# Expert stage of a hybrid picture kernel: token normalisation moved from GpSimd to ScalarE, and the next batch's preparation moved earlier in the round

## Chip, cores and metric

The kernel runs on one core of one Trainium2 chip. The metric is the device time of one execution in microseconds (us); lower is better. Of TensorE the profile shows the matmuls (PE) and the weight loads (PEld); DVE is VectorE, ACT is ScalarE, POOL is GpSimd, SP is the queue engine that starts most DMAs.

## What is computed

A picture tensor of 8 batches, 128 channels and 32 x 32 pixels goes through self-attention, then a Mamba block, then a mixture of 8 experts of which each token uses the best two. Everything is float32. The change touches the last part only:

```
t = t + _L1_ffn_ref(_ln_t(t), router_w, w1, b1, w2, b2)

def _ln_t(v, eps=1e-05):                     # per token, over its 128 channels
    return (v - mean(v)) / sqrt(var(v) + eps)

def _moe(tokens, router_w, w1, b1, w2, b2):  # tokens: 8 x 1024 rows of 128
    probs = softmax(tokens @ router_w.T)     # 8 experts
    rw, re = top_k(probs, 2);  rw = rw / max(rw.sum(-1), 1e-12)
    combine = zeros(N, 8) with rw at the two places re
    out = tokens
    for e in range(8):
        h = gelu(tokens @ w1[e] + b1[e], approximate=False)
        out = out + combine[:, e:e + 1] * (h @ w2[e] + b2[e])
    return out
```

## The kernel before

Every engine has its own program, written out by hand; the engines meet at semaphores. An instruction that waits blocks all that stand behind it on its engine. The stages are attention, Mamba scan (`scan`) and experts (`experts`), each a loop over the 8 batches.

**A round of the expert stage** is one batch b: 16 steps n, expert n // 2 on half n % 2 of the batch's 1024 tokens. In step n TensorE does the second product of n (`second`, L1042, four products of 128 columns, each in two passes) and then the first product of n + 2 (`expert`, which calls `split`, L792 to L794, three products of 512 columns that together keep float32 accuracy). Steps 14 and 15 already do first products 0 and 1 of batch b + 1. ScalarE applies the GELU of each first product (`gelu`, L1394) into one of two buffers `hid`. VectorE adds each second product, times the token's gate, into the sum `acc` (L1991, four instructions of 128 columns for each k = n). The second products go to PSUM banks 3, 6 and 7 in turn, n = 15 to bank 6; each waits for the sum of the step that used its bank before (`e_added`), which for n = 15 is the sum of n = 13.

**Beside this the same round prepares batch b + 1.** The parts stand at fixed steps:

- VectorE, `scores` (L1888), behind the sums of the k named: `statistics` (k = 0, the per-token variances, L1900 to L1906), `low` (k = 7, the low part of the turned tokens), `largest` (k = 9, the two best logits), `places` (k = 10), `softmax` (k = 12), `weights` (k = 13, the gates, ends at L1952), `turned` (k = 15, a cast of the turned gates, L1958). `biases` adds the gated second biases into `acc` (L1971) behind k = 0 of the batch's own round.
- GpSimd: `norm` (L602) makes the scale and shift of each token from the variances (L605 to L609), `token_norm` (L619) normalises into `un` with two instructions of 128 x 1024 (L625, L628), `start_sum` (L611) starts `acc` with residual plus normalised tokens (L616).
- TensorE: `turn_tokens` (n = 7, eight transposes, L1054), `logits` (n = 9, sixteen small products), `turn_weights` (n = 15, one transpose of the gates, L1073, for which it waits for `weights`), `second_biases` (n = 0 of the batch's own round, four products of 512 columns, L1083, behind `turned`), `turn_out` (n = 2, transposes of the finished sum of batch b - 1, L1093).
- ScalarE: `token_high` (behind gelu 9, copies the turned tokens, L1382), `gate_exponentials` (behind gelu 11, L1387, which needs another function table and so two table loads), `store` (behind gelu 4, copies the turned sum out, L1401). ScalarE also has a `token_norm` (L1368, eight instructions of 128 x 128 at L1375), which before is used for batch 0 only, in the last part of the scan.

`turn_tokens`, `second_biases` and `turn_out` all write the same two PSUM banks, `lo_banks`, so their order with the readers (`token_high`, `low`, `biases`, `store`) is fixed by waits.

Of the kernel before, what the change touches and what calls it, by code (L numbers as in the profile page):

```python
# [12 lines left out]
P = 128  # L13
# [3 lines left out]
def hybrid_kernel(nc, x, x_tok, wqk, bqk, wv, bv_rows, wo2, bo, ident, fold, group_mean,  # L17
# [37 lines left out]
    with ExitStack() as ctx:  # L55
# [3 lines left out]
        def sem(name):  # L59
            return ctx.enter_context(nc.semaphore(name))  # L60
# [217 lines left out]
        e_scaled = sem("e_scaled")  # L278
# [213 lines left out]
        def _(pool):  # L492
# [126 lines left out]
            def token_norm(b):  # L619

                pool.wait_ge(e_turned, b)
                pool.wait_ge(e_sum_started, b)
                pool.wait_ge(e_shift_ready, 2 * b + 2)
                xb = X[:, b, :].rearrange("p (t c) -> p t c", c=P)
                nc.gpsimd.tensor_tensor(un[:], xb, ers[:].rearrange("p (t o) -> p t o", o=1).to_broadcast([P, NT, P]),  # L625
                                        ALU.mult).then_inc(e_scaled, 1)
                pool.wait_ge(e_scaled, b)
                nc.gpsimd.tensor_tensor(un[:], un[:], enb[:].rearrange("p (t o) -> p t o", o=1).to_broadcast([P, NT, P]),  # L628
                                        ALU.add).then_inc(e_normed, 1)

            def experts(b, u, first, last):
                if not last:
                    norm(b + 1, 1 - u)
                    token_norm(b + 1)
                    start_sum(b + 1, 1 - u)
# [16 lines left out]
        def _(pe):  # L652
# [423 lines left out]
            def second_biases(b):  # L1076

                pe.wait_ge(e_gates_copied, b + 1)
                if b > 0:
                    pe.wait_ge(e_low_ready, b + 1)  # L1080
                for h in range(2):
                    for part in range(2):
                        last = nc.tensor.matmul(lo_banks[:, h, :], comb_t[:], b2_s[:, part, h * BANK:(h + 1) * BANK],  # L1083
                                                start=(part == 0), stop=(part == 1))
                last.then_inc(e_bias_product, 1)

            def turn_out(b, u):

                pe.wait_ge(e_added, 2 * NE * b + 2 * NE)
                if b < B - 1:  # L1090
                    pe.wait_ge(e_bias_added, b + 2)
                for t in range(NT):
                    done = nc.tensor.transpose(cols(lo_banks, t, P), acc[u][:, t, :], id_f[:])  # L1093
                done.then_inc(e_sum_turned, 1)

            def experts(b, u, first, last):
                for n in range(2 * NE):
                    second(b, n, first)
                    if n + 2 < 2 * NE:
                        expert(b, u, n + 2)  # L1100
                    elif not last:
                        expert(b + 1, 1 - u, n + 2 - 2 * NE)
                    if n == 0 and not first:
                        second_biases(b)
                    if n == 2 and not first:
                        turn_out(b - 1, 1 - u)
                    if not last:
                        if n == 7:
                            turn_tokens(b + 1)
                        if n == 9:  # L1110
                            logits(b + 1, 1 - u)
                        if n == 15:
                            turn_weights(b + 1, 1 - u)

# [50 lines left out]
        def _(act):  # L1165
# [237 lines left out]
            def experts(b, u, first, last):  # L1403
                for n in range(2, 2 * NE):
                    gelu(b, n)
                    if n == 4 and not first:
                        store(b - 1, 1 - u)
                    if not last:
                        if n == 9:
                            token_high(b + 1, 1 - u)  # L1410
                        if n == 11:
                            gate_exponentials(b + 1)
# [43 lines left out]
        def _(dve):  # L1456
# [377 lines left out]
            def scan(b, u, first, last):  # L1834
                parts = []
                if last:

                    statistics, low, largest, places, softmax, weights, turned = scores(0, 0)
                    parts = [(statistics, (), 1.5), (split_weights, (), 3.5), (low, (), 3.5), (largest, (), 4.5),
                             (places, (), 4.5), (softmax, (), 5.5), (weights, (), 5.5), (turned, (), 6.5),  # L1840
                             (biases, (0, 0), 7.5)]
# [46 lines left out]
            def scores(b, u):  # L1888
# [73 lines left out]
                return statistics, low, largest, places, softmax, weights, turned  # L1962

            def biases(b, u):

                dve.wait_ge(e_sum_started, b + 1)
                if b > 0:
                    dve.wait_ge(e_added, 2 * NE * b + 1)
                dve.wait_ge(e_bias_product, b + 1)
                sums = two(acc[u][:].rearrange("p t c -> p (t c)"))  # L1970
                ins = nc.vector.tensor_tensor(sums, lo_banks, sums, ALU.add)  # L1971
                ins.then_inc(e_bias_added, 1)
                if b > 0:
                    dve.wait_ge(e_bias_added, b + 1)

            def experts(b, u, first, last):

                parts = dict(zip((0, 7, 9, 10, 12, 13, 15), scores(b + 1, 1 - u))) if not last else {}
                dve.wait_ge(e_gates_ready, b + 1)
                dve.wait_ge(e_sum_started, b + 1)  # L1980
                if first:
                    dve.wait_ge(e_bias_added, 1)
                for k in range(2 * NE):
# [11 lines left out]
                    if k == 0 and not first:  # L1995
                        biases(b, u)
# [121 lines left out]
```

## Time and profile before

| what | value |
|---|---|
| time, median of 3 runs | 998.47 us (997.85 to 998.96) |
| profiled execution, its time | 997.85 us |
| its span, first to last instruction | 996.1 us |
| mean granted TensorE clock | 0.937 |
| expert stage, first second product to the end | 745.1 to 996.1 us |

The time of an execution is 1.75 us longer than the span of its instructions. Seven of the eight rounds carry the preparation of a next batch; their bias products start at 776.23, 807.64, 839.01, 870.64, 902.07, 933.50 and 965.13 us, so a round takes 31.4 to 31.6 us. All rows below are of the round from 805.78 us, batch 2, except where the line ahead says otherwise.

### The profile page before, as it was taken

The numbers are of one execution on the slowest core, as the hardware profiler recorded it, in microseconds if no ns is written. First come the engines' busy times: TensorE is split into PE (matmuls) and PEld (weight loads), VectorE is DVE, ScalarE is ACT, GpSimd is POOL, SyncE is SP. The second block draws the span as 40 slices with busy tenths as digits, with TensorE's granted clock in tenths as the row PEclk, the third lists the DMA queues.
The fourth block names the chain that finished last, engine by engine and source line by source line (L and its number), as shares of the span: only waits on it lengthen the run. The fifth ranks groups of instructions, "written<-read, shape, count | busy, mean of one in ns | idle before, by whom it ended". The sixth has DMA issues, their size and how long they took to land.

```text
span 996.1 us, 19583 instructions
## 1 busy us (share of the span) xinstructions
PE 879.3 (88%) x7534; PEld 687.1 (69%) x7534; DVE 742.0 (74%) x1959; ACT 503.0 (51%) x740; POOL 277.6 (28%) x264
## 2 busy tenths in 40 slices
PE   3788999999989788979899797979779999999997
PEld 2556656655666676767677685857558888888887
DVE  2767678767867668696858777776868898888985
ACT  1525455545577564747464646454315445554453
POOL 0025111011000534252524252427613330233200
PEclk9879999999999788899988898989999999999999
DMA  5531001101101230303030303032000000000001
GB/s 145 182 137 23 1 22 22 22 1 22 22 1 36 38 74 2 74 1 74 1 74 1 75 1 75 2 74 65 2 1 1 23 22 9 14 23 22 22 2 43
DMA packets 30892, 36.13 MB, mean 36 GB/s; under 512 B 4560, under 2 KB 24912, under 8 KB 30800
## 3 DMA queue, kind: packets, MB, share of 16 engines
q1 hardware_dynamic: 29648, 30.68, 12.6%
q10 hardware_dynamic: 1152, 4.19, 1.2%
q8 instruction: 61, 1.00, 0.4%
q14 instruction: 31, 0.25, 0.1%
HBM read 21.50 MB, written 4.98 MB: 27 GB/s over the span
## 4 chain that ended last, share of the span: by engine, by line
PE 61%; DVE 27%; issue 5%; ACT 4%; POOL 2%; SPq 0%; DMA 0%; DVEq 0%; ACTq 0%; POOLq 0%
PE ps L1042 7%; PE ps L713 6%; DVE cacc L1707 5%; DVE acc L1991 4%; PE ps L964 4%; PE ps L700 4%; PE ps L792 3%; PE ps L794 3%; PE ps L793 3%; PE ps L667 3%; PE ps L672 2%; PE ps L955 2%; PE ps L689 2%; DVE dcy L1799 2%; PE ps L948 2%
## 5 line engine op out<-in xcount | busy, mean ns | idle before, releaser
L1991 DVE SCALAR_TENSOR_TENSOR acc<-ps,comb,acc 128x128 f32<-128x128 f32 x512 | 139.9, 342 | 16.5 <-PE ps L1042 15.6
L1042 PEld LDWEIGHTS ps<-w_f,hid 128*128 128x128 f32 x1024 | 130.6, 191 | 19.9 <-ACT hid L1394 8.3
L1394 ACT ACTIVATE hid<-ps,b_f 128x512 f32<-128x512 f32 x128 | 87.2, 687 | 112.3 <-PE ps L794 112.2
L1042 PE MATMUL ps<-w_f,hid 128*128 128x128 f32 x1024 | 136.8, 277 | 5.7 <-ACT hid L1394 4.8
L570 POOL TENSOR_TENSOR srs<-sve,neg_half 128x1 f32<-128x1 f32 x64 | 50.9, 795 | 214.8 <-DVE gram L1816 214.8
L1564 DVE TENSOR_REDUCE nmax<-ps 128x1 f32<-128x1024 f32 x64 | 78.1, 1220 | 30.6 <-PE ps L672 30.3
L1707 DVE SCALAR_TENSOR_TENSOR cacc<-ps,cw,cacc 128x1023 f32<-128x1023 f32 (+5 forms) x72 | 91.8, 1275 | 10.8 <-ACT cacc L1266 9.9
L1335 ACT ACTIVATE dcy<-ps 128x1024 f32<-128x1024 f32 x64 | 65.1, 1017 | 55.9 <-PE ps L915 55.8
L1182 ACT ACTIVATE probs<-ps,nmax 128x1024 f32<-128x1024 f32 x64 | 71.3, 1114 | 38.8 <-DVE nmax L1564 35.8
L1799 DVE SCALAR_TENSOR_TENSOR dcy<-dcy,g_sb 128x1024 f32<-128x1024 f32 x64 | 86.1, 1345 | 0.1
L700 PEld LDWEIGHTS ps<-id_f,probs 128*128 128x128 f32 x512 | 59.8, 144 | 33.2 <-issue 23.5
L964 PE MATMUL ps<-y_w 128*128 128x256 f32 x256 | 76.7, 428 | 4.9 <-DVE X L1826 4.4
L700 PE MATMUL ps<-id_f,probs 128*128 128x128 f32 x512 | 69.7, 279 | 8.8 <-ACT pt L1188 6.7
L1188 ACT ACTIVATE pt<-ps 128x512 f32<-128x512 f32 x64 | 38.1, 595 | 77.1 <-PE ps L700 76.7
L1859 DVE TENSOR_TENSOR y_w<-ps,zs 128x256 f32<-128x256 f32 x64 | 27.0, 422 | 65.0 <-PE ps L955 51.1
L518 POOL TENSOR_TENSOR rs<-bve,neg_half 128x16 f32<-128x16 f32 x8 | 23.2, 2903 | 166.0 <-DVE bve L1612 166.0
L964 PEld LDWEIGHTS ps<-y_w 128*128 128x128 f32 x256 | 53.5, 215 | 17.9 <-DVE X L1826 4.4
L1569 DVE COPY pt<-ps 128x512 f32<-128x512 f32 x64 | 43.8, 685 | 27.7 <-PE ps L700 27.5
L713 PE MATMUL ps<-pt,v_f 128*64 128x512 f32 x256 | 63.9, 613 | 0.0
L792 PE MATMUL ps<-uh,w_h 128*128 128x512 f32 x128 | 61.1, 477 | 0.0
L1266 ACT ACTIVATE cacc<-ps,cb,cw 128x1024 f32<-128x1024 f32 x24 | 28.9, 1205 | 52.6 <-PE ps L794 52.5
L915 PE MATMUL ps<-rhs_c,lhs_c 128*128 128x512 f32 x128 | 48.5, 463 | 7.3 <-ACT dcy L1335 7.3
(214 smaller groups left out, 1909.2 us busy)
## 6 DMA issues: line engine op xcount, KB each, us to landing
c_dec<-exp_dram SPq DMA_DIRECT2D x32, 256.0 KB, 5.2
xc<-in_x SPq DMA_DIRECT2D x8, 512.0 KB, 3.6
q_b<-q_a SPq DMA_DIRECT2D x16, 256.0 KB, 2.8
X<-in_x_tok ACTq DMA_DIRECT2D x8, 512.0 KB, 5.4
c_rep<-cacc SPq DMA_DIRECT2D x32, 128.0 KB, 3.3
out<-o_ch SPq DMA_DIRECT2D x8, 512.0 KB, 2.6
w_f<-in_w SPq DMA_DIRECT2D x2, 512.0 KB, 3.7
cst_f<-in_sel_rows SPq DMA_DIRECT2D x1, 512.0 KB, 4.5
```

What stands on the lines that cost most here:

```text
L700: last = nc.tensor.transpose(T[:, h, k * P:(k + 1) * P], probs[:, j % 2, (4 * h + k) * P:(4 * h + k + 1) * P], id_f[:])
L713: last = nc.tensor.matmul(O[e * DV:(e + 1) * DV, h, :], v_f[u][:, k, :], pt[:, k, h * BANK:(h + 1) * BANK], start=(quarter == 0), stop=(qu ...
L792: nc.tensor.matmul(o, lhs[0], rhs[0], start=True, stop=False)
L964: last = nc.tensor.matmul(ps[:, 6 + n % 2, DI:BANK].rearrange("p (k t) -> p k t", k=2), y_w[:, g, k, :], y_w[:, g, k:5:4 - k, :], start=(g ...
L1042: last = nc.tensor.matmul(ps[:, Y_BANKS[n], t * P:(t + 1) * P], hid[n % 2][:, t * P:(t + 1) * P], w2_f[:, e, :], start=True, stop=True)
L1182: nc.scalar.activation(probs[:, j % 2, :].rearrange("p (a n) -> p a n", a=2), S[j % 2], ACT.Exp, bias=nmax[:, j:j + 1], accum_out=rsum[u][ ...
L1335: nc.scalar.activation(dcy[n % 3][:].rearrange("p (a h) t -> p a (h t)", a=2), ps[:, 4:6, :], ACT.Exp).then_inc(m_decay_ready, 1)
L1394: nc.scalar.activation(hid[n % 2][:], ps[:, 4 + n % 2, :], ACT.Gelu, bias=b1_f[:, n // 2:n // 2 + 1]).then_inc(e_hidden_ready, 1)
L1564: nc.vector.tensor_reduce(nmax[:, j:j + 1], S[j % 2], AX_XY, ALU.max, negate=True).then_inc(max_ready, 1)
L1707: ins = nc.vector.scalar_tensor_tensor(cacc[b % 3][0:rows, g, k:N], banks[:, 0:N - k], cw[0:rows, g, DCONV - 1 - k:DCONV - k], cacc[b % 3] ...
L1799: nc.vector.scalar_tensor_tensor(mix[n % 3][:], dcy[n % 3][:], 1.0, g_sb[u][:, c:c + 1, :].to_broadcast([P, NH, P]), ALU.min, ALU.mult).th ...
L1991: done = nc.vector.scalar_tensor_tensor(acc[u][:, tt, :], ps[:, bank, t * P:(t + 1) * P], comb[u][:, tt, e:e + 1], acc[u][:, tt, :], ALU.m ...
```

## The change

- The two GpSimd instructions of `token_norm` are gone; batches 1 to 7 use ScalarE's `token_norm`, behind gelu 5. The semaphore between the two is gone with them.
- The parts for batch b + 1 stand earlier: on VectorE at k = 0, 5, 7, 8, 10, 11, 12 instead of 0, 7, 9, 10, 12, 13, 15; on TensorE `turn_tokens` at n = 5 instead of 7, `logits` at 7 instead of 9, `turn_weights` at 12 instead of 15; on ScalarE `token_high` behind gelu 7 instead of 9, `gate_exponentials` behind 9 instead of 11.
- `second_biases` and `biases` of batch b + 1 stand in round b, at n = 13 and k = 13, instead of at the start of round b + 1. Two waits around them are dropped.
- `turn_out` stands at n = 1 instead of 2 and `store` behind gelu 3 instead of 4.

```diff
--- before.py
+++ after.py
@@ -275,7 +275,6 @@
         e_var_ready = sem("e_var_ready")
         e_rstd_ready = sem("e_rstd_ready")
         e_shift_ready = sem("e_shift_ready")
-        e_scaled = sem("e_scaled")
         e_normed = sem("e_normed")
         e_sum_started = sem("e_sum_started")
         e_turned = sem("e_turned")
@@ -616,22 +615,9 @@
                 nc.gpsimd.tensor_tensor(acc[u][:].rearrange("p t c -> p (t c)"), X[:, b, :],
                                         un[:].rearrange("p t c -> p (t c)"), ALU.add).then_inc(e_sum_started, 1)
 
-            def token_norm(b):
-
-                pool.wait_ge(e_turned, b)
-                pool.wait_ge(e_sum_started, b)
-                pool.wait_ge(e_shift_ready, 2 * b + 2)
-                xb = X[:, b, :].rearrange("p (t c) -> p t c", c=P)
-                nc.gpsimd.tensor_tensor(un[:], xb, ers[:].rearrange("p (t o) -> p t o", o=1).to_broadcast([P, NT, P]),
-                                        ALU.mult).then_inc(e_scaled, 1)
-                pool.wait_ge(e_scaled, b)
-                nc.gpsimd.tensor_tensor(un[:], un[:], enb[:].rearrange("p (t o) -> p t o", o=1).to_broadcast([P, NT, P]),
-                                        ALU.add).then_inc(e_normed, 1)
-
             def experts(b, u, first, last):
                 if not last:
                     norm(b + 1, 1 - u)
-                    token_norm(b + 1)
                     start_sum(b + 1, 1 - u)
 
             attended(pool, attend)
@@ -1076,8 +1062,6 @@
             def second_biases(b):
 
                 pe.wait_ge(e_gates_copied, b + 1)
-                if b > 0:
-                    pe.wait_ge(e_low_ready, b + 1)
                 for h in range(2):
                     for part in range(2):
                         last = nc.tensor.matmul(lo_banks[:, h, :], comb_t[:], b2_s[:, part, h * BANK:(h + 1) * BANK],
@@ -1087,7 +1071,7 @@
             def turn_out(b, u):
 
                 pe.wait_ge(e_added, 2 * NE * b + 2 * NE)
-                if b < B - 1:
+                if not isinstance(b, int) or b < B - 1:
                     pe.wait_ge(e_bias_added, b + 2)
                 for t in range(NT):
                     done = nc.tensor.transpose(cols(lo_banks, t, P), acc[u][:, t, :], id_f[:])
@@ -1100,17 +1084,17 @@
                         expert(b, u, n + 2)
                     elif not last:
                         expert(b + 1, 1 - u, n + 2 - 2 * NE)
-                    if n == 0 and not first:
-                        second_biases(b)
-                    if n == 2 and not first:
+                    if n == 1 and not first:
                         turn_out(b - 1, 1 - u)
                     if not last:
+                        if n == 5:
+                            turn_tokens(b + 1)
                         if n == 7:
-                            turn_tokens(b + 1)
-                        if n == 9:
                             logits(b + 1, 1 - u)
-                        if n == 15:
+                        if n == 12:
                             turn_weights(b + 1, 1 - u)
+                        if n == 13:
+                            second_biases(b + 1)
 
             pe.wait_ge(attn_weights_loaded, 16 * 9)
             group_means(0)
@@ -1403,12 +1387,14 @@
             def experts(b, u, first, last):
                 for n in range(2, 2 * NE):
                     gelu(b, n)
-                    if n == 4 and not first:
+                    if n == 3 and not first:
                         store(b - 1, 1 - u)
                     if not last:
+                        if n == 5:
+                            token_norm(b + 1)
+                        if n == 7:
+                            token_high(b + 1, 1 - u)
                         if n == 9:
-                            token_high(b + 1, 1 - u)
-                        if n == 11:
                             gate_exponentials(b + 1)
                 if not last:
                     gelu(b + 1, 0)
@@ -1835,10 +1821,10 @@
                 parts = []
                 if last:
 
-                    statistics, low, largest, places, softmax, weights, turned = scores(0, 0)
+                    statistics, low, largest, places, softmax, weights, turned, biases = scores(0, 0)
                     parts = [(statistics, (), 1.5), (split_weights, (), 3.5), (low, (), 3.5), (largest, (), 4.5),
                              (places, (), 4.5), (softmax, (), 5.5), (weights, (), 5.5), (turned, (), 6.5),
-                             (biases, (0, 0), 7.5)]
+                             (biases, (), 7.5)]
                 for c in range(NT):
                     n = NT * b + c
                     if first:
@@ -1959,27 +1945,20 @@
 
                     assert n[0] == EXPERT_STEPS, n
 
-                return statistics, low, largest, places, softmax, weights, turned
-
-            def biases(b, u):
-
-                dve.wait_ge(e_sum_started, b + 1)
-                if b > 0:
-                    dve.wait_ge(e_added, 2 * NE * b + 1)
-                dve.wait_ge(e_bias_product, b + 1)
-                sums = two(acc[u][:].rearrange("p t c -> p (t c)"))
-                ins = nc.vector.tensor_tensor(sums, lo_banks, sums, ALU.add)
-                ins.then_inc(e_bias_added, 1)
-                if b > 0:
-                    dve.wait_ge(e_bias_added, b + 1)
+                def biases():
+
+                    dve.wait_ge(e_sum_started, b + 1)
+                    dve.wait_ge(e_bias_product, b + 1)
+                    sums = two(acc[u][:].rearrange("p t c -> p (t c)"))
+                    nc.vector.tensor_tensor(sums, lo_banks, sums, ALU.add).then_inc(e_bias_added, 1)
+
+                return statistics, low, largest, places, softmax, weights, turned, biases
 
             def experts(b, u, first, last):
 
-                parts = dict(zip((0, 7, 9, 10, 12, 13, 15), scores(b + 1, 1 - u))) if not last else {}
+                parts = dict(zip((0, 5, 7, 8, 10, 11, 12, 13), scores(b + 1, 1 - u))) if not last else {}
+                dve.wait_ge(e_bias_added, b + 1)
                 dve.wait_ge(e_gates_ready, b + 1)
-                dve.wait_ge(e_sum_started, b + 1)
-                if first:
-                    dve.wait_ge(e_bias_added, 1)
                 for k in range(2 * NE):
                     e, h = k // 2, k % 2
                     dve.wait_ge(e_second_product, 2 * NE * b + k + 1)
@@ -1992,8 +1971,6 @@
                                                               comb[u][:, tt, e:e + 1], acc[u][:, tt, :],
                                                               ALU.mult, ALU.add)
                     done.then_inc(e_added, 1)
-                    if k == 0 and not first:
-                        biases(b, u)
                     if k in parts:
                         parts[k]()
 
```

No instruction of TensorE or VectorE is added or removed. On ScalarE, one round before, from the store of the last batch on (`hid` is the GELU's output, `uh` the high part of the turned tokens, `tex` the exponentials):

```order
L1401 ACTIVATE o_ch<-ps 128x1024
L1394 ACTIVATE hid<-ps,b_f 128x512 x5
L1382 ACTIVATE uh<-ps 128x1024
L1394 ACTIVATE hid<-ps,b_f 128x512 x2
L1387 ACT_TABLE_LOAD
L1387 ACTIVATE tex<-tsh 128x64
L1394 ACT_TABLE_LOAD
L1394 ACTIVATE hid<-ps,b_f 128x512 x9
```

and the same stretch now:

```order
L1385 ACTIVATE o_ch<-ps 128x1024
L1378 ACTIVATE hid<-ps,b_f 128x512 x2
L1359 ACTIVATE un<-X,enb,ers 128x128 x8
L1378 ACTIVATE hid<-ps,b_f 128x512 x2
L1366 ACTIVATE uh<-ps 128x1024
L1378 ACTIVATE hid<-ps,b_f 128x512 x2
L1371 ACT_TABLE_LOAD
L1371 ACTIVATE tex<-tsh 128x64
L1378 ACT_TABLE_LOAD
L1378 ACTIVATE hid<-ps,b_f 128x512 x10
```

The normalisation is eight instructions between two GELUs, with no table load of its own; the copy and the exponentials stand two GELUs earlier.

On TensorE, before, from the end of step 15 into the next round: the gate transpose (L1073), second product and first product of step 0, then the bias products (L1083):

```order
L794 MATMUL ps<-uh,w_l 128x512
L1073 MATMUL ps<-id_f,comb_s 128x128
L1042 MATMUL ps<-w_f,hid 128x128 x4
L792 MATMUL ps<-uh,w_h 128x512
L793 MATMUL ps<-ul,w_h 128x512
L794 MATMUL ps<-uh,w_l 128x512
L1083 MATMUL ps<-b_s,comb_t 128x512 x4
```

Now, the end of step 12 and step 13:

```order
L780 MATMUL ps<-uh,w_l 128x512
L1059 MATMUL ps<-id_f,comb_s 128x128
L1028 MATMUL ps<-w_f,hid 128x128 x4
L778 MATMUL ps<-uh,w_h 128x512
L779 MATMUL ps<-ul,w_h 128x512
L780 MATMUL ps<-uh,w_l 128x512
L1067 MATMUL ps<-b_s,comb_t 128x512 x4
```

The pieces are the same; between the last product of the logits and the gate transpose there were six steps (n = 10 to 15) and are now five (n = 8 to 12).

On VectorE, before, from the last instruction of the gates (`comb_s`) to the statistics (k = 14 and 15, cast, k = 0, bias addition, statistics):

```order
L1952 TENSOR_TENSOR comb_s<-comb,comb_h 128x64
L1991 SCALAR_TENSOR_TENSOR acc<-ps,comb,acc 128x128 x8
L1958 CAST comb_t<-ps 128x128
L1991 SCALAR_TENSOR_TENSOR acc<-ps,comb,acc 128x128 x4
L1971 TENSOR_TENSOR acc<-ps,acc 128x1024
L1900 BN_STATS est<-X 128x6 x8
```

Now (k = 12, cast, k = 13, bias addition, then k = 14, 15 and 0, statistics):

```order
L1938 TENSOR_TENSOR comb_s<-comb,comb_h 128x64
L1970 SCALAR_TENSOR_TENSOR acc<-ps,comb,acc 128x128 x4
L1944 CAST comb_t<-ps 128x128
L1970 SCALAR_TENSOR_TENSOR acc<-ps,comb,acc 128x128 x4
L1953 TENSOR_TENSOR acc<-ps,acc 128x1024
L1970 SCALAR_TENSOR_TENSOR acc<-ps,comb,acc 128x128 x12
L1886 BN_STATS est<-X 128x6 x8
```

The cast comes one set of sums behind the gates instead of two, and the bias addition is no longer ahead of the statistics.

## Rows read from the trace of the kernel before

**Rows 1.** The page's busy time of each engine: us, share, instructions.

```profile
PE 879.3 (88%) x7534; PEld 687.1 (69%) x7534; DVE 742.0 (74%) x1959; ACT 503.0 (51%) x740; POOL 277.6 (28%) x264
```

**Rows 2.** Stretches, one round: busy PE, PEld, DVE, ACT, POOL, clock, DMA.

```profile
805.70:837.10 31.40, 30.78 (x215) 27.37 (x214) 27.24 (x127) 15.77 (x21) 8.21 (x6) 1.00 0.05 18
```

**Rows 3.** Table of waits, expert stage: us in total, times, longest.

```profile
PEld ps L1083 <- DVE comb_t L1958: 3.7, 7, 0.6
```

**Rows 4.** Timeline of TensorE, one round: start, length, line, operation, idle before.

```profile
805.78 1.05 PE L1042 MATMUL ps<-w_f,hid 128*128 128x128 f32 x8
...
807.64 1.20 PE L1083 MATMUL ps<-b_s,comb_t 128*128 128x512 f32 x4
808.68 1.05 PE L1042 MATMUL ps<-w_f,hid 128*128 128x128 f32 x8
...
819.08 1.05 PE L1042 MATMUL ps<-w_f,hid 128*128 128x128 f32 x8
...
820.66 1.03 PE L1054 MATMUL ps<-id_f,un 128*128 128x128 f32 x8
821.53 1.06 PE L1042 MATMUL ps<-w_f,hid 128*128 128x128 f32 x8
...
824.70 0.17 PE L1065 MATMUL ps<-rw_s,uh 128*128 128x16 f32 x1
...
826.40 1.14 PE L1042 MATMUL ps<-w_f,hid 128*128 128x128 f32 x8
...
828.08 1.05 PE L1042 MATMUL ps<-w_f,hid 128*128 128x128 f32 x8
...
830.27 1.16 PE L1042 MATMUL ps<-w_f,hid 128*128 128x128 f32 x8 [0.44 <-ACT hid L1394]
...
833.56 1.05 PE L1042 MATMUL ps<-w_f,hid 128*128 128x128 f32 x8
...
835.38 1.13 PE L1042 MATMUL ps<-w_f,hid 128*128 128x128 f32 x8
...
837.05 0.27 PE L1073 MATMUL ps<-id_f,comb_s 128*128 128x128 f32 x1
```

**Rows 5.** Timeline of ScalarE, same round.

```profile
820.86 0.69 ACT L1394 ACTIVATE hid<-ps,b_f 128x512 f32<-128x512 f32 x1 [0.90 <-PE ps L794]
821.73 1.02 ACT L1382 ACTIVATE uh<-ps 128x1024 fp32r<-128x1024 f32 x1 [0.18 <-PE ps L1054]
...
827.96 0.26 ACT L1387 ACTIVATE tex<-tsh 128x64 f32<-128x64 f32 x1 [1.07 <-DVE tsh L1922]
```

**Rows 6.** Timeline, batch 0's normalisation on ScalarE and its transposes, last scan round.

```profile
712.81 3.19 ACT L1375 ACTIVATE un<-X,enb,ers 128x128 f32<-128x128 f32 x8 [4.96 <-POOL enb L609]
...
716.14 1.56 PE L1054 MATMUL ps<-id_f,un 128*128 128x128 f32 x8 [2.00 <-ACT un L1375]
```

**Rows 7.** Timeline of VectorE, the round of rows 4.

```profile
807.30 0.28 DVE L1958 CAST comb_t<-ps 128x128 fp32r<-128x128 f32 x1
...
812.70 0.17 DVE L1906 TENSOR_SCALAR eve<-emv 128x8 f32<-128x8 f32 x1
...
822.79 1.23 DVE L1910 TENSOR_TENSOR ul<-ps,uh 128x1024 fp32r<-128x1024 f32 x1 [1.50 <-ACT uh L1382]
...
826.59 0.29 DVE L1916 TENSOR_REDUCE lg<-ps 128x64 f32<-128x128 f32 x1 [0.50 <-PE ps L1066]
...
836.46 0.23 DVE L1952 TENSOR_TENSOR comb_s<-comb,comb_h 128x64 f32<-128x64 f32 x1
```

**Rows 8.** Timeline of GpSimd, same round: first normalising instruction.

```profile
815.32 1.90 POOL L625 TENSOR_TENSOR un<-X,ers 128x1024 f32<-128x1024 f32 x1 [0.17 <-POOL enb L609]
```

**Rows 9.** Stretches in the last scan round, and TensorE's timeline there.

```profile
716.00:720.00 4.00, 3.86 (x14) 3.40 (x15) 3.97 (x4) 2.85 (x3) 3.92 (x3) 0.57 0.00 0
728.00:730.00 2.00, 0.99 (x5) 0.89 (x6) 1.93 (x8) 0.00 (x0) 0.43 (x1) 1.00 0.00 0
...
729.01 1.13 PE L964 MATMUL ps<-y_w 128*128 128x256 f32 x4 [1.62 <-DVE X L1826]
```

## Prediction

> **What bounds the kernel now.** The change touches only the expert stage, so I read that stage and not the whole span. TensorE is busy 88% of the span [rows 1]. In one round of the stage, the stretch from 805.70 to 837.10 us, it is busy 30.78 of 31.40 us at a granted clock of 1.00, while VectorE has 27.2, ScalarE 15.8 and GpSimd 8.2 [rows 2]. So TensorE sets the pace, and what counts is every place where it waits. ScalarE and GpSimd have room on average, but a free share does not help an instruction that sits in the wrong place of a queue. The table of waits of the stage names one that the change touches: the bias products (L1083) wait 7 times for the turned gates, 3.7 us in all [rows 3]. The timeline of TensorE gives the frame [rows 4]: one step (second product n, then first product n+2) takes 1.58 us, as from 819.08 to 820.66; the eight transposes of the tokens take 0.87 (820.66 to 821.53); the logits take 1.70 (824.70 to 826.40). Per round of 31.4 us there are three places that are longer than their work:
> - n = 12, after the exponentials on ScalarE: 830.27 against a due 829.66 (828.08 is the start of n = 11), 0.61 late.
> - n = 15, which reuses the bank of n = 13 and needs VectorE's sum of n = 13: 835.38 against 833.56 + 1.58 = 835.14, 0.24 late, and its own step is then 1.67 long (the gate transpose behind it starts at 837.05), 0.09 over 1.58.
> - the bias products: they start at 807.64; the step ahead of them (n = 0) begins at 805.78, so they were due at 807.36: 0.28 late, and 1.04 long (to 808.68) where four products at the pace of 0.23 need 0.93.
>
> **The change part by part.** The frame below counts from the start of second product n = 4 as time 0.
>
> Token normalisation moves from two GpSimd instructions (1.90 us each, the first is in [rows 8]) to eight ScalarE instructions between gelu(5) and gelu(6). GpSimd has no one behind it who is late, so taking the work off gives nothing by itself. On ScalarE the same eight instructions stand once in the trace, for batch 0: 3.19 us [rows 6], and the eight transposes start 0.14 after they end (716.00 to 716.14). Their order now: a GELU starts 0.20 after the step behind its first product (820.66 to 820.86) and takes 0.69 [rows 5]. So gelu(5) runs 0.20 to 0.89, the normalisation 0.89 to 4.08, and the token transposes can start at 4.22. TensorE arrives there after n = 4 and n = 5, at 2 x 1.58 = 3.16. **Wait: 1.06 us**, and 0.11 for the slower start behind a wait (the second product at 830.27, which waited, is 1.16 long, the one at 819.08 is 1.05 [rows 4]). In the trace of before there is no such wait: GpSimd was done well before n = 7.
>
> Is the input there at 0.89? The scales come from GpSimd 2.28 us after VectorE's variances (812.70 + 0.17 = 812.87, to 815.32 - 0.17 = 815.15 [rows 7, 8]). VectorE now does its statistics after k = 0 without the bias addition ahead of them; they end some 2.4 us before time 0, so the scales are there about 0.1 before it. The cover is about one microsecond; without it the wait grows one for one.
>
> What is queued behind the normalisation: gelu(6) and gelu(7) end at 4.77 and 5.46. Second product 6 comes at 4.22 + 0.87 = 5.09, so it does not wait. Then the copy of the high part, 1.02 [rows 5] (5.46 to 6.48), and VectorE's low part, 1.23 [rows 7]: 7.7. The logits are reached at 5.09 + 3.16 = 8.25, so they keep 0.6 of cover; VectorE sits idle some 2.7 us instead of 1.50 [rows 7], which costs nothing, as its sums for k = 6 and 7 still end at 9.8, before the logits at 8.25 + 1.89 (824.70 to 826.59) = 10.14.
>
> From the logits on, everything keeps its distance for a while: the parts of VectorE move from k = 7, 9, 10, 12, 13 to 5, 7, 8, 10, 11, the exponentials from n = 11 to 9. So the 0.61 behind the exponentials stays, with the same cause.
>
> **The gate transpose does not keep its distance.** It stood at n = 15, two steps behind the VectorE part it needs (weights, at k = 13), and stands at n = 12, one step behind (k = 11). VectorE is the one who is late there: from the first reduction at 826.59 to the last subtraction at 836.46 + 0.23 = 836.69 it waits for nobody [rows 7], 10.1 us. TensorE gets five steps between the logits and the gate transpose instead of six: from 826.40 to 833.56 are four of them (n = 10 to 13, now 8 to 11), plus 1.58 is 835.14. It must wait until 836.69 and a hand-over of 0.06 (VectorE's cast ends at 807.58, the bias products start at 807.64 [rows 4, 7]) to 0.14 (716.00 to 716.14). **Wait: 1.6 us**, and 0.11 again for the restart. Before, it arrived at 837.05, 0.36 after the gates. Behind the wait stand second product 13 and all GELUs.
>
> What goes: the bias products stand at n = 13, two steps behind the gate transpose; VectorE takes the four sums of k = 12 and the cast (0.28 [rows 7]) and is done some 1.3 us after the gates, TensorE arrives 1.8 after them (0.1, the transpose's 0.11 and a step), so no wait: 0.28 and 0.11 saved. Second product 15 waited 0.24 because weights stood between k = 13 and it; now it finds k = 13 summed: 0.24 and 0.09 saved. **Saved: 0.72 us.** The bias addition costs VectorE the same in the new place, and it waits some 0.7 for its product. The transposes of the sums come one step earlier (n = 1); VectorE has finished k = 15 about 2.5 us before. The dropped waits (low part ahead of the bias products, sum ahead of the bias addition) had long been satisfied and are worth nothing.
>
> **The sum.** Added per round 1.06 + 0.11 + 1.60 + 0.11 = 2.88, saved 0.72, net 2.16 us. Seven rounds carry a next batch: 7 x 2.16 = 15.1 us. The profiled execution has a span of 996.1 and a time of 997.85, so 997.85 + 15.1 = 1013.0. The median of the three runs is 0.6 higher than this execution, inside the 0.2% (about 2 us) that a measurement of this kernel can tell from no change, so I leave the figure at 1013.0. Bounds: the shortest ScalarE instruction beside it, the exponentials of 64 columns, takes 0.26 [rows 5], and eight of these are 2.1, which would hide; 3.4 is the other end. That gives 0 to 1.3 for the first wait, and I take the row of the same instructions. The gate wait could be 1.4 to 1.8. With these ends 1003.4 to 1016.
>
> **Rivals.**
> 1. The normalisation hides. If ScalarE needed only about 2.1 us for it, the token transposes would not wait: 2.16 - 1.17 = 0.99 a round, 1004.8. Against it speaks the row of 3.19, for it that this row stands in another stage. Chance 0.11.
> 2. The clock. Longer gaps in TensorE could drop it to the lower level. In the trace a gap of 2.00 us ahead of 716.14 was followed by a granted clock of 0.57 from 716 to 720, most of it at the lower level of 1.2 GHz [rows 6, 9]; a lone gap of 1.62 ahead of 729.01 left it at 1.00 [rows 9]. The new gaps are 1.6 and 1.06, with 0.6 between. A drop as in that row loses 0.43 x 4 = 1.7 us of TensorE a round, 12 in all: 1025. Chance 0.08. The Trainium skill ("TensorE: Matmul & The Clock Gate", section "What's actually happening") says that the gate sets the clock by how busy TensorE has been lately, and that throttled is its default state. By that rule wider gaps work against this change even though the work is the same; the two rows agree with the direction of it, and the new gaps lie on the side of the one that did no harm.
> 3. **Faster.** VectorE reaches the gates in time and ScalarE hides: then only the 0.72 saved is left, 7 x 0.72 = 5 us, 993. The place is the chain from the reduction of the logits to the gates; the point from which it decides is a chain of 8.5 us instead of 10.1. It could come about if VectorE's small instructions there ran faster without GpSimd's reading beside them, but GpSimd stands still in that stretch in the trace of before. Chance 0.04.
> 4. Only the first wait appears or both are small, and the net is within two microseconds: 998. Chance 0.03. The same with 1000 to 1004: 0.04.
>
> **How the numbers follow.** The forecast, both waits, has 0.70, nearly all of it between 1009 and 1017. The range of 8 in 10 takes in rival 1 and leaves out the clock and the fast cases: 1003 to 1018. Faster by over 0.2%: 0.04. Within: 0.03. Slower: 0.93.
>
> **What would show it.** In the profile of the changed kernel: the eight ScalarE instructions at 3.2 us between two GELUs; idle time of TensorE ahead of the token transposes, released by ScalarE, near 1.06 and seven times; idle time ahead of the gate transpose, released by VectorE, near 1.6 and seven times; none ahead of the bias products; a round of 33.5 to 33.6 us instead of 31.4; the granted clock of a round still 1.00. It would be wrong if the round stays under 32, or if a wait that I did not name, such as second products behind late sums, shows up.

## The result and the profile after

The changed kernel takes 1012.43 us (median of 4 runs) against 998.16 us (median of 4). One of its four runs took 1137.84 us at a mean granted clock of 0.727; it is in that median but not in the ratio below, no trace of it was kept, and the median of the other three, as of all 25 others on record, is 1011.16 us. The ratio is 1.0152 with a 95% interval of 1.0117 to 1.0187, so the changed kernel is slower by 1.5%, some 15 us.

The profiled execution of the changed kernel has a span of 1012.5 us, 16.4 more than before. The expert stage, from the first second product to the end, is 1012.5 - 747.6 = 264.9 us against 251.0, so 13.9 us lie there. The other 2.5 us lie ahead of the stage, where both kernels have the same instructions; over the ten profiles of this study the stage begins between 743.3 and 747.6 us, so this part is scatter. From here on rounds are compared, not spans: seven gate transposes stand one round apart.

| kernel | round, mean of six | stage |
|---|---|---|
| before | 31.49 | 251.0 |
| after | 33.42 | 264.9 |

The busy times of one round after, columns as in [rows 2]:

```profile
807.90:841.30 33.40, 30.73 (x214) 27.40 (x214) 27.31 (x128) 18.60 (x29) 4.41 (x4) 1.00 0.04 17
```

TensorE is busy 30.73 us as before (30.78), only the round is 33.4 us long: nothing was added to its work, all of the loss is waiting. ScalarE has 18.6 instead of 15.8, GpSimd 4.4 instead of 8.2. The granted clock is 1.00 in both.

The table of waits of the expert stage after names the places (us in total, times, longest; the weight load PEld ahead of a matmul waits first, the matmul PE with it):

```profile
DVE ul L1896 <- ACT uh L1366: 16.8, 7, 2.5
PEld ps L1059 <- issue: 13.5, 7, 2.0
PE ps L1059 <- DVE comb_s L1938: 10.7, 7, 1.5
...
PEld ps L1040 <- ACT un L1359: 7.8, 7, 1.2
...
PE ps L1040 <- ACT un L1359: 4.8, 7, 0.8
```

There is no row in which the bias products (now L1067) wait any more, where [rows 3] had 3.7 us. L1059 is the gate transpose, L1040 the token transposes: both new, seven times each. VectorE's wait for the high part (L1896) grew from 1.50 us [rows 7] to 2.4 a round.

TensorE's timeline of one round, the lines that answer to [rows 4] and [rows 6]:

```profile
807.87 0.30 PE L1059 MATMUL ps<-id_f,comb_s 128*128 128x128 f32 x1 [1.52 <-DVE comb_s L1938]
...
809.69 1.09 PE L1067 MATMUL ps<-b_s,comb_t 128*128 128x512 f32 x4
810.62 1.05 PE L1028 MATMUL ps<-w_f,hid 128*128 128x128 f32 x8
...
812.20 1.05 PE L1028 MATMUL ps<-w_f,hid 128*128 128x128 f32 x8
...
821.01 1.05 PE L1028 MATMUL ps<-w_f,hid 128*128 128x128 f32 x8
...
822.60 1.05 PE L1028 MATMUL ps<-w_f,hid 128*128 128x128 f32 x8
...
825.03 1.09 PE L1040 MATMUL ps<-id_f,un 128*128 128x128 f32 x8 [0.68 <-ACT un L1359]
825.96 1.06 PE L1028 MATMUL ps<-w_f,hid 128*128 128x128 f32 x8
...
830.84 1.14 PE L1028 MATMUL ps<-w_f,hid 128*128 128x128 f32 x8
...
834.70 1.16 PE L1028 MATMUL ps<-w_f,hid 128*128 128x128 f32 x8 [0.44 <-ACT hid L1378]
...
837.97 1.05 PE L1028 MATMUL ps<-w_f,hid 128*128 128x128 f32 x8
...
841.27 0.30 PE L1059 MATMUL ps<-id_f,comb_s 128*128 128x128 f32 x1 [1.54 <-DVE comb_s L1938]
```

The token transposes were due 1.59 after 822.60, at 824.19, and start at 825.03: 0.84 late. From 822.60 to 825.96 it is 3.36 where a step and the transposes need 2.45, so the wait costs 0.91 in all. The gate transpose was due at 837.97 + 1.59 = 839.56 and starts at 841.27: 1.71 late. Behind the gate transpose at 807.87 the next step and the transpose take 1.82 until 809.69 instead of 1.69, so 1.84 in all, if all of that 0.13 is put down to the wait (the run e7 below has most of it without one). The bias products start without a wait and take 0.93 (to 810.62). Second product 15 does not wait either: it comes at 812.20, 1.58 behind second product 14 at 810.62. The wait behind the exponentials is as before: second product at 834.70, 0.44 of idle time.

What made them wait stands in the timelines of ScalarE, GpSimd and VectorE, as in [rows 5, 7, 8]:

```profile
821.21 0.69 ACT L1378 ACTIVATE hid<-ps,b_f 128x512 f32<-128x512 f32 x1 [0.90 <-PE ps L780]
821.80 3.17 ACT L1359 ACTIVATE un<-X,enb,ers 128x128 f32<-128x128 f32 x8
824.88 1.24 ACT L1378 ACTIVATE hid<-ps,b_f 128x512 f32<-128x512 f32 x2
826.16 1.02 ACT L1366 ACTIVATE uh<-ps 128x1024 fp32r<-128x1024 f32 x1
```

```profile
820.72 0.20 POOL L608 TENSOR_TENSOR enb<-enb,neg_one 128x8 f32<-128x8 f32 x1
```

```profile
827.21 1.22 DVE L1896 TENSOR_TENSOR ul<-ps,uh 128x1024 fp32r<-128x1024 f32 x1 [2.39 <-ACT uh L1366]
...
831.02 0.29 DVE L1902 TENSOR_REDUCE lg<-ps 128x64 f32<-128x128 f32 x1 [0.51 <-PE ps L1052]
...
840.89 0.23 DVE L1938 TENSOR_TENSOR comb_s<-comb,comb_h 128x64 f32<-128x64 f32 x1
```

The eight normalising instructions run from 821.80 to 824.97, the transposes start 0.06 later. The shift was ready at 820.92, 0.9 us before, so on ScalarE the scales did not set the start; its place in the queue behind gelu 5 did. VectorE's chain from the reduction of the logits to the gates runs from 831.02 to 841.12, 10.1 us as before.

### The profile page after: what moved, and what is told of

Read it like the earlier page. It is cut to its first block, busy times and chain, and to the rows that moved or that the text cites. A ratio compares the mean times of both kernels' runs of the same rounds, so it can differ in the third digit from the quotient of the medians.

```text
span 1012.5 us, 19616 instructions
## 1 busy us (share of the span) xinstructions
PE 879.7 (87%) x7534; PEld 686.5 (68%) x7534; DVE 740.6 (73%) x1959; ACT 522.8 (52%) x796; POOL 250.1 (25%) x250
## 4 chain that ended last, share of the span: by engine, by line
PE 60%; DVE 25%; ACT 6%; issue 5%; POOL 2%; SPq 0%; DMA 0%; DVEq 0%; ACTq 0%; POOLq 0%
PE ps L1028 7%; PE ps L699 6%; DVE cacc L1693 4%; PE ps L950 4%; PE ps L686 4%; PE ps L778 3%; DVE acc L1970 3%; PE ps L780 3%; PE ps L779 3%; PE ps L653 3%; PE ps L941 2%; PE ps L658 2%; ACT un L1359 2%; PE ps L934 2%; PE ps L675 2%
## 5 line engine op out<-in xcount | busy, mean ns | idle before, releaser
L1550 DVE TENSOR_REDUCE nmax<-ps 128x1 f32<-128x1024 f32 x64 | 78.1, 1221 | 30.7 <-PE ps L658 30.4
L950 PE MATMUL ps<-y_w 128*128 128x256 f32 x256 | 74.4, 417 | 3.3 <-DVE X L1812 2.8
L653 PE MATMUL ps<-k_a,q_a 128*128 128x512 f32 x128 | 48.5, 462 | 6.1 <-ACT probs L1166 4.4
```

What stands on the lines that cost most here:

```text
L653: nc.tensor.matmul(S[j % 2][:, h, :], q_a[u][:, j * P:(j + 1) * P], k_a[u][:, h * BANK:(h + 1) * BANK], start=True, stop=False)
L950: last = nc.tensor.matmul(ps[:, 6 + n % 2, DI:BANK].rearrange("p (k t) -> p k t", k=2), y_w[:, g, k, :], y_w[:, g, k:5:4 - k, :], start=(g ...
L1550: nc.vector.tensor_reduce(nmax[:, j:j + 1], S[j % 2], AX_XY, ALU.max, negate=True).then_inc(max_ready, 1)
```

## Experiments

Each run is built on one of the two kernels or on an earlier run, with one or two edits. "Round" is the mean of the six distances between gate transposes in the profile, "stage" is from the first second product to the end of the span. The ratio is against the kernel before, run on the same chip.

| run | built on | round | stage | ratio, 95% interval |
|---|---|---|---|---|
| e1_gate_later | after | 31.83 | 253.7 | 1.0011 (0.9990 to 1.0031) |
| e2_gpsimd_norm | after | 33.46 | 265.9 | 1.0107 (1.0068 to 1.0145) |
| e3_norm_alone | before | 33.11 | 262.5 | 1.0117 (1.0080 to 1.0153) |
| e5_gate_one_step | before | 32.62 | 259.0 | 1.0073 (1.0039 to 1.0106) |
| e4_split_norm | e1 | 30.95 | 247.6 | 0.9989 (0.9964 to 1.0015) |
| e6_split_only | after | 32.57 | 258.9 | 1.0091 (1.0068 to 1.0114) |
| e7_split_chain | e4 | 30.83 | 246.7 | 0.9965 (0.9945 to 0.9985) |
| e8_chain_shorter | after | 32.89 | 261.1 | 1.0116 (1.0084 to 1.0149) |

The ratios scatter more than the stages, since the 745 us ahead of the stage vary by up to 4 us between runs; e6 and e8 with stages 2.2 us apart have ratios 0.0025 apart, e2 and e6 with stages 7.0 apart only 0.0016. Where rounds differ by some tenths, the round decides.

**Is it the distance of the gate transpose?** On the changed kernel:

```diff
-                        if n == 12:
+                        if n == 13:
                             turn_weights(b + 1, 1 - u)
-                        if n == 13:
+                        if n == 14:
                             second_biases(b + 1)
...
-                parts = dict(zip((0, 5, 7, 8, 10, 11, 12, 13), scores(b + 1, 1 - u))) if not last else {}
+                parts = dict(zip((0, 5, 7, 8, 10, 11, 12, 14), scores(b + 1, 1 - u))) if not last else {}
```

> The changed kernel with the gate transpose at n = 13 instead of 12, the bias products at n = 14 and the bias addition behind k = 14. My theory: TensorE waits 1.7 us a round at the gate transpose because it stands one step behind the gates; one step more leaves at most 0.1 to 0.2 of it. A round falls from 33.40 to 31.6 to 31.8 us, the expert stage (first second product to the end of the span) from 264.9 to 253 us, the time by 11 to 12 us. Rival: VectorE is simply full, and the wait only moves to the bias products or to second product 15; then the round stays at 33.2 or more.

Round 31.83, 1.59 below the changed kernel and just above the 31.6 to 31.8 expected; most of the loss is gone. TensorE around the gate transpose in this run:

```profile
834.37 1.05 PE L1028 MATMUL ps<-w_f,hid 128*128 128x128 f32 x8
...
836.07 0.30 PE L1059 MATMUL ps<-id_f,comb_s 128*128 128x128 f32 x1
...
837.89 1.10 PE L1067 MATMUL ps<-b_s,comb_t 128*128 128x512 f32 x4
```

Due at 834.37 + 1.59 = 835.96, started at 836.07: 0.11 of wait left, and the bias products follow without one. The wait did not move to another place, so it was not VectorE's total.

**The same step, taken in the kernel before.** One step less between gates and transpose, nothing else:

```diff
-                        if n == 15:
+                        if n == 14:
                             turn_weights(b + 1, 1 - u)
...
-                parts = dict(zip((0, 7, 9, 10, 12, 13, 15), scores(b + 1, 1 - u))) if not last else {}
+                parts = dict(zip((0, 7, 9, 10, 12, 13, 14), scores(b + 1, 1 - u))) if not last else {}
```

> The kernel before with the one change that the gate transpose stands at n = 14 and the cast behind it at k = 14 (15 and 15 before). My theory: TensorE arrives 1.6 us before the gates; second product 15 (0.33) and the bias products (0.39) stop waiting in exchange. Net +1.0 us a round: round 32.4, stage 258, time 1005. Rival: the parts only change places, VectorE's total is what counts; then the round is 31.4 or 0.7 lower and the time the same or 5 us lower.

Round 32.62, 1.13 above the kernel before (expected 1.0 above a round of 31.4, which was a little short of the mean of 31.49). TensorE:

```profile
837.23 1.05 PE L1042 MATMUL ps<-w_f,hid 128*128 128x128 f32 x8
...
840.52 0.30 PE L1073 MATMUL ps<-id_f,comb_s 128*128 128x128 f32 x1 [1.56 <-DVE comb_s L1952]
```

Due at 838.82, started at 840.52: 1.70 late. The bias products and second product 15 no longer wait, which gives part of it back, as the rival had it; but the price of the step is larger than what it gives.

**How the wait follows the length of the chain.** On the changed kernel, VectorE's `softmax` and `weights` one set of sums earlier:

```diff
-                parts = dict(zip((0, 5, 7, 8, 10, 11, 12, 13), scores(b + 1, 1 - u))) if not last else {}
+                parts = dict(zip((0, 5, 7, 8, 9, 10, 12, 13), scores(b + 1, 1 - u))) if not last else {}
```

> The changed kernel with only softmax and weights behind k = 9 and 10 instead of 10 and 11, the gate transpose still at n = 12. My theory: the gates come one set of sums (1.07 us) earlier behind the logits, so the wait at the gate transpose falls from 1.71 to 0.6 us: round 33.4 to 32.4, stage 264.9 to 257.5, time 7 us below the changed kernel. Rival: the one step between weights and transpose is what counts, or the exponentials set the end of the chain; then the wait stays above 1.4.

```profile
833.99 1.05 PE L1028 MATMUL ps<-w_f,hid 128*128 128x128 f32 x8
...
836.25 0.30 PE L1059 MATMUL ps<-id_f,comb_s 128*128 128x128 f32 x1 [0.50 <-DVE comb_s L1938]
836.40 1.13 PE L1028 MATMUL ps<-w_f,hid 128*128 128x128 f32 x8
...
838.42 1.21 PE L1067 MATMUL ps<-b_s,comb_t 128*128 128x512 f32 x4 [0.19 <-DVE comb_t L1944]
839.46 1.05 PE L1028 MATMUL ps<-w_f,hid 128*128 128x128 f32 x8
```

The wait at the gate transpose is 836.25 - 835.58 = 0.67, as expected from 1.71 less one set of sums. But the round fell by 0.53 only, not 1.0: the cast still stands behind k = 12, now two sets of sums behind the gates, and the bias products wait for it again (838.42 instead of 838.07, which is 1.82 behind the gate transpose, and 1.04 long instead of 0.93). I had not counted that: an expectation right at the place it looked at and wrong in the sum, because a part that stayed where it was got farther from its source.

**Is it ScalarE as such that delays the token transposes?** The changed kernel with GpSimd's `token_norm` of before put back and the call on ScalarE taken out:

```diff
+            def token_norm(b):
...
                 if not last:
                     norm(b + 1, 1 - u)
+                    token_norm(b + 1)
                     start_sum(b + 1, 1 - u)
...
-                        if n == 5:
-                            token_norm(b + 1)
```

> The changed kernel with the token normalisation back on GpSimd, all else as changed. My theory: what delays the token transposes is that 3.2 us of normalisation start only when scale and shift are there (GpSimd: 0.17 + 1.90 + 0.08 + 1.90 = 4.05 us from the end of the shift, ScalarE: 3.17 us, but begun 0.9 later, behind gelu 5), so both are done at the same time within 0.1 us and the wait of 0.85 us stays: round 33.3 to 33.5, stage 264 to 266, time unchanged within 1 us. Rival: ScalarE as such is the cause (the GELUs behind the normalisation come late); then the round falls by about 0.9 us and the time by 6 to 7 us.

Round 33.46, that of the changed kernel (33.42). GpSimd and TensorE in this run:

```profile
818.34 1.90 POOL L625 TENSOR_TENSOR un<-X,ers 128x1024 f32<-128x1024 f32 x1 [0.17 <-POOL enb L609]
820.32 1.90 POOL L628 TENSOR_TENSOR un<-un,enb 128x1024 f32<-128x1024 f32 x1
```

```profile
819.82 1.05 PE L1042 MATMUL ps<-w_f,hid 128*128 128x128 f32 x8
...
822.27 1.09 PE L1054 MATMUL ps<-id_f,un 128*128 128x128 f32 x8 [0.69 <-POOL un L628]
```

TensorE waits 822.27 - 821.41 = 0.86, now for GpSimd. In the place n = 5 the token transposes come too early for either engine. In the kernel before, GpSimd was in time with the same two instructions; the second one there:

```profile
817.30 1.90 POOL L628 TENSOR_TENSOR un<-un,enb 128x1024 f32<-128x1024 f32 x1
```

It ended at 819.20, and the transposes stood two steps later than now and came at 820.66 [rows 4], 1.46 after it; two steps are 3.17. The statistics stay behind k = 0, so this part too lost distance: n = 7 became n = 5. That both engines make TensorE wait the same is a coincidence of two roads. GpSimd begins as soon as scale and shift are there (818.17, first instruction at 818.34) and needs 3.88; ScalarE begins 0.88 after the shift (820.92 to 821.80), behind gelu 5, and needs 3.17.

**The move of the normalisation alone,** on the kernel before:

```diff
-                    token_norm(b + 1)
                     start_sum(b + 1, 1 - u)
...
                     if not last:
+                        if n == 5:
+                            token_norm(b + 1)
                         if n == 9:
                             token_high(b + 1, 1 - u)
```

> The kernel before with the one change that the token normalisation stands on ScalarE behind gelu 5. My theory: gelu 6 then ends 4.8 us after the start of step 4, while second product 6 is due at 3.2 us and no token transposes stand there to fill the time (they stay at n = 7): TensorE waits 1.6 us at second product 6, 0.1 more for the restart, a round of 31.4 becomes 33.1, the stage 251 becomes 263, the time 998 becomes 1010. Rival: ScalarE is only half busy and takes the work in its gaps; then the time is that of before within 1 us.

Round 33.11, as expected. ScalarE and TensorE:

```profile
816.35 0.69 ACT L1380 ACTIVATE hid<-ps,b_f 128x512 f32<-128x512 f32 x1 [0.56 <-PE ps L780]
817.04 3.19 ACT L1361 ACTIVATE un<-X,enb,ers 128x128 f32<-128x128 f32 x8
820.13 1.24 ACT L1380 ACTIVATE hid<-ps,b_f 128x512 f32<-128x512 f32 x2
```

```profile
817.74 1.05 PE L1028 MATMUL ps<-w_f,hid 128*128 128x128 f32 x8
...
820.85 1.16 PE L1028 MATMUL ps<-w_f,hid 128*128 128x128 f32 x8 [1.36 <-ACT hid L1380]
```

Second product 6 was due at 819.33 and starts at 820.85, 1.52 late, released by the GELU. Half of ScalarE's time is free in a round of the kernel before (15.8 of 31.4 us are busy [rows 2]), and 3.2 us more cost 1.6 us all the same. Between two GELUs there are only 0.9 us free (0.90 of idle time in [rows 5]), and a GELU may come only 0.7 late: it ends 0.20 + 0.69 into the step ahead of the second product that needs it, and a step is 1.58.

**Sharing the normalisation out.** GpSimd takes tiles 0 to 3, ScalarE tiles 4 to 7; e6 does it on the changed kernel, e4 on e1:

```diff
+            def half_norm(b):
...
+                xb = X[:, b, 0:N // 2].rearrange("p (t c) -> p t c", c=P)
...
             def turn_tokens(b):
 
                 pe.wait_ge(e_normed, b + 1)
+                if b > 0:
+                    pe.wait_ge(e_half_normed, b)
...
-                for t in range(NT):
+                for t in range(NT // 2 if b > 0 else 0, NT):
                     last = nc.scalar.activation(un[:, t, :], X[:, b, t * P:(t + 1) * P], ACT.Identity,
```

> The changed kernel with only the normalisation shared out between GpSimd and ScalarE; the gate transpose stays at n = 12. My theory: the two waits are independent, the gate chain starts at the logits and moves along with them. Round 33.4 to 32.5, stage 264.9 to 258.5, time 6 us below the changed kernel, the wait at the gate transpose still 1.7. Rival: the time won is lost at the gate transpose; then the round stays at 33.4 and that wait grows to 2.6.

> As the run with the gate transpose at n = 13, and the token normalisation of batches 1 to 7 shared out: GpSimd does tiles 0 to 3 (two instructions of 128 x 512), ScalarE tiles 4 to 7 behind gelu 5. My theory: both halves are done about 1.6 us after they begin, before TensorE reaches the token transposes, so the 0.85 us of wait there and about 0.05 of restart go: a round of 31.8 becomes 30.9, the stage 253.7 becomes 247, the time about 4 us below the kernel before (ratio 0.996). Rival: the saving is given back at the next wait (logits, exponentials or gates), as the preparation is one long chain from the scales to the gates; then the round stays at 31.8 and the ratio at 1.001.

Rounds 32.57 and 30.95, 0.85 and 0.88 below the kernel that each was built on. In e6:

```profile
815.70 1.64 ACT L1378 ACTIVATE un<-X,enb,ers 128x128 f32<-128x128 f32 x4
```

```profile
815.03 1.04 POOL L628 TENSOR_TENSOR un<-X,ers 128x512 f32<-128x512 f32 x1 [0.17 <-POOL enb L610]
816.15 1.04 POOL L631 TENSOR_TENSOR un<-un,enb 128x512 f32<-128x512 f32 x1
```

```profile
818.10 1.03 PE L1059 MATMUL ps<-id_f,un 128*128 128x128 f32 x8
...
830.99 1.05 PE L1045 MATMUL ps<-w_f,hid 128*128 128x128 f32 x8
...
834.27 0.30 PE L1078 MATMUL ps<-id_f,comb_s 128*128 128x128 f32 x1 [1.53 <-DVE comb_s L1957]
```

Both halves end by 817.34, the token transposes come at 818.10 and no longer wait, and the wait at the gate transpose is 834.27 - 832.58 = 1.69, unchanged. The two waits are independent; nothing is given back. Taking both away, e1 by 1.59 and e4 by 0.88 more, leaves a round 0.54 below that of the kernel before. e4 in the stage is 3.4 us below the kernel before, but its ratio of 0.9989 does not tell it from 1.

**The best version.** e4 with the earlier softmax and weights of e8, where the gate transpose has its extra step:

```diff
-                parts = dict(zip((0, 5, 7, 8, 10, 11, 12, 14), scores(b + 1, 1 - u))) if not last else {}
+                parts = dict(zip((0, 5, 7, 8, 9, 10, 12, 14), scores(b + 1, 1 - u))) if not last else {}
```

> As the shared-out run with the gate transpose at n = 13, and VectorE's softmax and weights behind k = 9 and 10 instead of 10 and 11. The 0.12 us of wait left at the gate transpose goes, with its restart: round 30.7 to 30.8, time 1 us lower than that run, which the comparison can hardly tell. If sums of k = 9 to 11 come too late for the second products that reuse their banks, a new wait of up to 0.5 us a round shows at second products 12 to 14.

Round 30.83 (30.7 to 30.8 expected), stage 246.7, 4.3 us below the kernel before; ratio 0.9965 (0.9945 to 0.9985), 992.79 us. Of TensorE's waits for another engine in a round only the one behind the exponentials is left. TensorE around the gate transpose:

```profile
830.14 1.05 PE L1045 MATMUL ps<-w_f,hid 128*128 128x128 f32 x8
...
831.73 0.27 PE L1078 MATMUL ps<-id_f,comb_s 128*128 128x128 f32 x1
831.85 1.13 PE L1045 MATMUL ps<-w_f,hid 128*128 128x128 f32 x8
...
833.52 1.09 PE L1086 MATMUL ps<-b_s,comb_t 128*128 128x512 f32 x4
```

The gate transpose is in time, 1.59 behind the second product, and yet the next step is a long one: the bias products start 1.79 behind the transpose, where the changed kernel with its wait has 1.82 and the kernel before 1.69. So 0.10 of the 0.13 is there without a wait and need not be its price; what it comes from is open. Against the kernel before the round is 0.66 shorter: about the 0.72 that the prediction counted as saved, less this 0.10.

## Why the prediction was right

Predicted 1013.0, measured 1012.43 (1011.16 as the median of the 25 others); slower was given 0.93.

- **Gate transpose, predicted wait 1.60 and 0.11, measured 1.71 and 0.13.** The wait was right and its cause is shown from both sides: one step more takes it away (e1), one step less brings it into the kernel before (e5), a chain shorter by one set of sums shortens it by 1.04 (e8). The hand-over from VectorE was 0.15 (841.12 to 841.27), just above the 0.06 to 0.14 that was assumed. The second term was right in size by luck: it was taken for the price of restarting behind a wait, and in e7 0.10 of it is there without a wait.
- **Token transposes, predicted 1.06 and 0.11, measured 0.84 and 0.07.** The mechanism was right, the two together 0.26 too large. The eight instructions began 0.10 before the GELU ahead of them had ended (821.80 against 821.21 + 0.69), took 3.17 and not 3.19, and TensorE followed after 0.06 and not 0.14. The Trainium skill ("ScalarE: Activation LUTs", section "What ACT_TABLE_LOAD costs") says that back-to-back instructions overlap by some 93 ns; the trace agrees, with 0.10.
- **Saved: 0.72 predicted.** The bias products and second product 15 do not wait in the profile after, and e7, where the new waits are gone, is 0.66 below the kernel before; no run takes the two parts of the saving apart. The prediction puts the bias products two steps behind the gate transpose, which is a slip: it is one step, n = 12 to 13, and its sum (1.8) counts one.
- **Sum: 2.16 predicted, 1.93 measured** (33.42 - 31.49). Of the 0.23, the token transposes are 0.26 and the gates the other way 0.13; 0.09 more is that two of the six rounds of before were 0.2 longer than the one I worked with. Over seven rounds 1.93 is 13.5 us against 15.1. That 1012.43 lies within a microsecond of 1013.0 is luck: 1011.16 is 1.8 below, and the part ahead of the stage alone scatters by 4.
- **VectorE's idle time for the high part, predicted 2.7, measured 2.39,** harmless as said: the logits start at 829.13 and have no wait, and VectorE still waits 0.51 for them.
- **The clock** stayed at 1.00 in the rounds of the profile after, with gaps of 1.5 us and 0.7 in each, as it did behind the gap of 1.62 in [rows 9].
- That the normalisation hides (rival 1) fell with the 0.84. It would have needed half of the work, which e6 shows: 32.57.

What the prediction did not say: the token transposes would have waited just as long for GpSimd (e2). It spoke of the wait as a price of ScalarE, and of the gate transpose as the part that does not keep its distance; the token transposes had lost two steps as well, and in the place n = 5 either engine is late. With the transposes in their old place the move to ScalarE costs 1.6 a round by another road (e3). Both could have been worked out from the trace of before, but the prediction worked out only the combination.

## What to carry to other kernels

When a chain of small parts is moved ahead in a round, count the steps between each part and the one that needs it, before and after. Here most parts kept their distance. The gate transpose lost one step to the gates and waits 1.7 us a round; the token transposes lost two steps to the statistics and wait 0.84. An engine that is half free has its free time in pieces: 3.2 us of work between two instructions that the bound engine waits for fit only as far as one piece and the slack of the next. If the work can be cut, give each of two engines the half that fits its gap.

## What the runs showed of the hardware

- Behind a wait TensorE's next second product takes 1.13 to 1.16 us instead of 1.05: 1.16 behind the waits for a GELU, 1.13 behind the gate transpose that waited for VectorE. Behind the logits it takes 1.14 with no wait at all (826.40 in [rows 4], 830.84 after), and behind the gate transpose of e7 1.13, so the 0.1 us are not always a price of waiting.
- GpSimd's instructions on 128 x 512 take 1.04 us and on 128 x 1024 1.90 (e6, e2), so by a straight line through the two, which is an estimate, 0.18 is fixed and cutting costs little; ScalarE's four instructions take 1.64 against 3.17 for eight.
- Behind the exponentials ScalarE loads the table of the GELU again, 1.28 us, and the GELU follows at once. In the changed kernel:

```profile
832.39 0.26 ACT L1371 ACTIVATE tex<-tsh 128x64 f32<-128x64 f32 x1 [1.07 <-DVE tsh L1908]
832.67 1.28 ACT L1378 ACT_TABLE_LOAD   x1
833.96 1.26 ACT L1378 ACTIVATE hid<-ps,b_f 128x512 f32<-128x512 f32 x2
```

The load from 832.67 ends at 833.95 and the GELU begins at 833.96. The Trainium skill ("ScalarE: Activation LUTs", section "What ACT_TABLE_LOAD costs") gives a switch of tables about 2.66 us, of which 1.38 are a drain. In this trace the exponentials end at 832.65 (832.39 + 0.26), the load begins at 832.67 and the GELU at 833.96, so the switch took 1.31 with no drain on either side, and the trace decides here.
